# Two-layer graph network: edge weights in PSUM for the message multiply, and ScalarE builds the wide one-hots of 27 counted groups

**Trace summary.** The page is one execution under the profiler, slowest core; times in us unless marked ns, Lnnn a source line. Parts: engine busy times, 40 slices in busy tenths (PEclk is TensorE's granted clock), DMA queues, the critical chain, the costliest instruction groups (busy, mean ns, idle before and its releaser), DMA issues.

```text
span 1727.6 us, 28342 instructions
## 1 busy us (share of the span) xinstructions
PE 1330.0 (77%) x8020; PEld 822.1 (48%) x8020; DVE 1249.4 (72%) x2952; ACT 547.5 (32%) x1572; POOL 1252.6 (73%) x1277
## 2 busy tenths in 40 slices
PE   4266778777888888654798888788888888788886
PEld 3122333333333333333566666566656666566665
DVE  7578899898989898765775666566565666666563
ACT  3478333333311111222432322333223322333221
POOL 3377777777777777773777777777777777777774
PEclk8677798989989899755898999899998999999998
DMA  3333233333333233331332223322233222332221
GB/s 107 74 71 70 70 74 73 73 75 72 73 71 76 72 75 74 74 76 41 81 80 75 71 73 78 84 75 71 73 82 80 76 73 73 84 78 74 72 75 48
DMA packets 144216, 128.17 MB, mean 74 GB/s; under 512 B 54323, under 2 KB 122675, under 8 KB 144052
## 3 DMA queue, kind: packets, MB, share of 16 engines
q0 software_dynamic: 40192, 86.90, 20.7%
q1 hardware_dynamic: 103428, 39.31, 8.8%
q10 hardware_dynamic: 432, 0.07, 0.0%
HBM read 120.92 MB, written 5.22 MB: 73 GB/s over the span
## 4 chain that ended last, share of the span: by engine, by line
POOL 40%; issue 15%; DVE 8%; PE 4%; SPq 2%; DMA 1%; ACT 1%; DVEq 1%; POOLq 0%; ACTq 0%
POOL work L659 40%; DVE big L1133 5%; PE ps L1614 2%; SPq L538 1%; DVE big L1104 1%; SPq L536 1%; DVEq L1096 1%; DMA w_sb<-vtab 1%; PE ps L1577 1%; PE ps L1602 0%; SPq L534 0%; DVE work L1089 0%; ACT ohT L744 0%; PE ps L1584 0%; DVE keep L1078 0%
## 5 line engine op out<-in xcount | busy, mean ns | idle before, releaser
L659 POOL DMA_INDIRECT work<-table,src_i x706 | 686.0, 972 | 239.8 <-issue 215.0
L650 POOL DMA_INDIRECT work<-table,src_i x550 | 550.9, 1002 | 212.1 <-issue 167.4
L1731 PE MATMUL ps<-keep,work 128*128 128x384 bf16 x2525 | 454.9, 331 | 2.2 <-DVE work L1369 1.4
L1744 PE MATMUL ps<-work 128*128 128x128 f32 x1616 | 243.6, 314 | 143.5 <-DMA work<-table,src_i 137.1
L1614 PE MATMUL ps<-big 128*17 128x512 f32 x800 | 282.6, 671 | 66.4 <-DVE big L1133 61.9
L1731 PEld LDWEIGHTS ps<-keep,work 128*128 128x128 bf16 x2525 | 251.9, 103 | 148.9 <-issue 7.9
L1744 PEld LDWEIGHTS ps<-work 128*128 128x128 f32 x1616 | 228.8, 225 | 170.2 <-issue 168.2
L1133 DVE SCALAR_TENSOR_TENSOR big<-ps,big 128x512 f32<-128x512 f32 x400 | 272.3, 739 | 2.6 <-PE ps L1602 1.1
L1390 DVE TENSOR_TENSOR big<-big,ps 128x128 f32 x404 | 116.5, 288 | 203.1 <-PE ps L1744 161.8
L881 ACT ACTIVATE ohT<-typ_f,row_f 128x128 f32<-128x128 int32 x202 | 70.1, 394 | 399.1 <-PE ps L1719 382.6
L1369 DVE TENSOR_TENSOR work<-selfs,proj 128x640 bf16<-128x640 int16 x250 | 116.8, 488 | 50.4 <-PE ps L1731 45.2
(11 more groups left out here) (185 smaller groups left out, 1345.6 us busy)
## 6 DMA issues: line engine op xcount, KB each, us to landing
work<-table,src_i POOLq DMA_INDIRECT x1256
typ_f<-typ_r SPq DMA_DIRECT2D x202, 64.0 KB
dstb<-dst_r SPq DMA_DIRECT2D x138, 64.0 KB
w_sb<-vtab SPq DMA_DIRECT2D x552, 1.0 KB
dstb<-src_r SPq DMA_DIRECT2D x101, 64.0 KB
table<-big SPq DMA_DIRECT2D x5, 360.0 KB, 3.8
out<-work SPq DMA_DIRECT2D x25, 64.0 KB
table<-keep SPq DMA_DIRECT2D x23, 64.0 KB
```

What stands on the lines that cost most here:

```text
L650: nc.gpsimd.indirect_dma_start(out=g0[:, gi % SL, t, :], out_offset=None, in_=table0, in_offset=bass.IndirectOffsetOnAxis(ap=src_i[:, tile ...
L659: nc.gpsimd.indirect_dma_start(out=g1[:, s, t, :], out_offset=None, in_=table1, in_offset=bass.IndirectOffsetOnAxis(ap=src_i[:, gi * G + t ...
L1731: last = mm(cols((6 + s % 2) * 512, 3 * D), ohx[:, c % OHS, j, :], split[:, b].rearrange("p k c -> p (k c)"), start=(b == 0), stop=(b == N ...
L1744: last = mm(cols((2 + s % 2) * 512 + t // S1 * B * W1, B * W1), g1[:, s, t, :], sel1[:, s % 2, t].rearrange("p b w -> p (b w)"), start=(t ...
```

**Starting point.**

| what | value |
|---|---|
| measured time, median of 3 | 1733.47 us |
| the profiled execution's own time | 1729.32 us |
| its span | 1727.6 us |
| busy: PE, DVE, ACT, POOL | 1330.0, 1249.4, 547.5, 1252.6 us |
| first layer's gathers (L650), 550 of them | issued from 67.5 to 785.9 us |
| message multiply (L1089) on DVE | x69, 1292 ns each |
| first message multiply, last one | 83.7 us, 796.0 us |
| busy of 100 us, 300 to 400 us: PE, DVE, ACT, POOL | 78.40, 90.06, 34.87, 76.51 us |
| busy of 100 us, 600 to 700 us: PE, DVE, ACT, POOL | 87.91, 91.43, 19.80, 76.51 us |

**Reference program.**

```python
# N = 3125 nodes, E = 103125 edges (sorted by dst, a loop at every node), D = 128, H = 8 heads, C = 16
edge_index = jnp.stack([src, dst])
h = jnp.maximum(_layernorm(x, axis=-1), 0.0)
x = x + _L0_gnn_ref(h, edge_index, W, att_src, att_dst, bias)      # the first layer
h = jnp.maximum(_layernorm(x, axis=-1), 0.0)
x = x + _L1_gnn_ref(h, src, dst, edge_type_32, edge_weight1, ...)  # the second layer

# first layer
h = (x @ W).reshape(n, H, C)
e = jax.nn.leaky_relu(a_src[src] + a_dst[dst], 0.2)
ex = jnp.exp(e - m[dst])                     # m: largest e of the node
alpha = ex / segment_sum(ex, dst)[dst]
out = segment_sum(h[src] * alpha[:, :, None], dst).reshape(n, H * C) + bias
```

**Patch.** The tile `pt` moves from SBUF to the free columns of PSUM bank 0, behind the destination weights `ade`. Since both now share a bank, the matmuls that write the next turn's `ade` wait for the message multiply and not for the maximum before it. The wide one-hots (`rhs`, 4 x 500 elements for each group) of groups 37 to 63 are made by ScalarE, as relu(1 - (x - i)^2), and no longer by a comparison on VectorE; TensorE waits for ScalarE's semaphore there. In the dealing, a turn's room is carried over from turn to turn, it is 6.1 and not 6.3, and a count on ScalarE takes 0.8 of it instead of 1.9.

```diff
-    turns, at = [], 0
+    turns, at, room = [], 0, 8.3
     for t in range(NS):
-        room = 14.0 if t == 0 else 6.3
+        room += 6.1
         turns.append([])
         while at < len(todo) and room > 0:
             kind, i = todo[at]
-            room -= 1.9 if kind == "count" else 0.7
+            room -= 0.7 if kind == "product" else 1.9 if i < WINDOW_READY else 0.8
...
-        pt = sb("pt", [P, G, H])
...
         ade = bank(0, G * H)
+        pt = bank(0, G * H, G * H).rearrange("p (t h) -> p t h", t=G)
...
+            def high_one_hot(g):
+                act.wait_ge(s_cm, g - 1)
+                for j in range(S0):
+                    last = nc.scalar.activation(rhs[:, g % 2, j, :], iota16, ACT.Square, scale=-1.0,
+                                                bias=chi_f[:, g * S0 + j:g * S0 + j + 1])
+                last.then_inc(s_hsq, 1)
+                act.wait_ge(s_hsq, g - WINDOW_READY + 1)
+                nc.scalar.activation(rhs[:, g % 2], rhs[:, g % 2], ACT.Relu, scale=-1.0, bias=1.0).then_inc(s_rha, 1)
...
+                        if g >= high_of:
+                            high_one_hot(g)
+                            high_of = g + 1
...
+                        if g == high_of and g - 2 <= max(counts_of(t), default=-1):
+                            high_one_hot(g)
+                            high_of = g + 1
...
-                    in1=pt[:].unsqueeze(3).to_broadcast([P, G, H, HF]), op=ALU.mult).then_inc(s_msg, 1)
+                    in1=pt.unsqueeze(3).to_broadcast([P, G, H, HF]), op=ALU.mult).then_inc(s_msg, 1)
...
-                                high_one_hot(i)
+                                if i < WINDOW_READY:
+                                    high_one_hot(i)
...
                 if gi:
-                    pe.wait_ge(s_v0, gi)
+                    pe.wait_ge(s_msg, gi)
...
-                pe.wait_ge(s_rh, g + 1)
+                if g < WINDOW_READY:
+                    pe.wait_ge(s_rh, g + 1)
+                else:
+                    pe.wait_ge(s_rha, g - WINDOW_READY + 1)
```

More of the change, by code:

```diff
@@ L363, in build @@
         s_rh = sem("s_rh")
+        s_hsq = sem("s_hsq")
+        s_rha = sem("s_rha")
         s_cm = sem("s_cm")
@@ L813, in _ @@
                 one_hot_T(1)
-                ahead_of = LOS
+                ahead_of, high_of = LOS, WINDOW_READY
                 for t in range(NS):
@@ L1085, in message0 @@
                 dve.wait_ge(got0[s], gathered0(gi))
-                nc.vector.tensor_tensor(out=pt[:], in0=g0[:, s, :, ROWF:ROW0],
+                nc.vector.tensor_tensor(out=pt, in0=g0[:, s, :, ROWF:ROW0],
                                         in1=ade.rearrange("p (t h) -> p t h", t=G), op=ALU.max).then_inc(s_v0, 1)
```

**After the run.** Faster: a run takes 0.64% less time than it did.

| kernel | median | ratio to before, 95% interval |
|---|---|---|
| before (4 runs) | 1732.78 us | |
| after (4 runs) | 1719.49 us (1718.63 to 1725.64) | 0.9936 (0.9921 to 0.9952) |

The kernel is faster by 13.3 us by the medians and by about 11 by the ratio (0.0064 of 1733). So the two traces differ by 3.7 us only, and what follows looks for where turns gain and lose, not for the whole 13.3.

A forecast was written before the change was run, and what follows sets the result against it. The prediction took GpSimd's row gathers to bound the first layer. It summed 1733.5 - 30 (gather delays removed) + 4 (given back in turns after the products) = about 1708 us, range 1701 to 1722.

The forecast's parts named there:

- the multiply with both inputs in SBUF holds gathers up: First layer: VectorE's message multiply delays gathers from 0.95 to a mean 1.002 us; weights in PSUM should stop this.
- GpSimd sets the pace: First layer: GpSimd issues 550 gathers back to back, waiting for nobody, from 67.5 to 785.9 us.
- the 30 us: First layer: 550 gathers lose 0.055 us each; the change removes nearly all 30 us from the path.
- the ring: First layer: the ring of four gather groups absorbs some 30 us if Scalar falls behind.
- The turn that it reckoned with: First layer: a turn of eight gathers falls from about 10.25 us to 10.0.
- VectorE's relief: First layer: one-hots on Scalar free 39 us of VectorE, needed as turns shorten; the sum has no term for it.
- ScalarE costs about 111 us: Scalar's one-hots for 27 groups cost about 4.1 us each; about 80% busy in some 30 turns, may fall behind.
- the turns after the products give 2 to 4 us back: Turns after the products: bound by SyncE's loads and Scalar at about 10.9 us, slower than GpSimd; 2 to 4 us returned.

**Why the prediction was right about the gathers and twice too large in the sum.**

**What the kernel gained, and from what.** The change made the kernel 13.3 us faster (1732.78 to 1719.49; ratio 0.9936, 0.9921 to 0.9952). The main cause is relief of the chain of turns on VectorE, by one-hots moved to ScalarE and turns dealt anew, with the faster gathers needed to let it through. On top of the weights in PSUM alone (1740.5 us) the new dealing took the kernel to 1728.36 us and the one-hots on ScalarE to 1719.49, 21 us in all. No part gains as much alone: the weights in PSUM alone gave 1740.5 us, the one-hots on ScalarE alone 1738.74, the one-hots with the new dealing 1730.17, and the weights in PSUM with the new dealing 1728.36. Two bounds lie close together here, the gathers and the chain of turns, and lowering one shows only down to the other.

**That the multiply with both inputs in SBUF holds gathers up, and with one in PSUM does not: right.** The gathers' mean fell from 1002 to 949 ns, 28.9 us in all, against 30 forecast (the prediction took 0.055 us for each where its rows give 0.052, which is 28.6). In the trace of before, the 67 gathers that start under the multiply took 1364 ns on average, some 28 us more than undisturbed ones; in that of after, 64 such gathers took 947. The Trainium skill, in "SBUF — State Buffer", section "Who interferes with whom", says that a VectorE instruction with two SBUF inputs contends with a GpSimd instruction that reads SBUF, and one with at most one SBUF input, outside the 2-port modes, does not; the trace agrees, with 1.65 us for a gather under the multiply before and 0.94 us after.

**That GpSimd sets the pace, so that the 30 us come off the path: this step failed.** It was argued from gathers that never wait. But an engine that never waits may simply be ahead. In the kernel before, the multiply of a turn began 15 to 20 us after its last gather in most turns, and never sooner than 5.9 us; where gathers did bind (weights in SBUF, the rest as after, turns 60 to 68) it followed within 1.9 to 3.8 us, and VectorE waited for the rows. The pace was set by the chain of turns over VectorE and TensorE. Speeding up the gathers alone made the kernel 0.5% slower (1740.5 us): they ran ahead until the ring was full and waited 23.0 us for it. In the traces of before and after they ended 22.6 us sooner and the wait behind them grew from 24.8 to 44.0 us. The term was worth 10.7 us by the medians and not 30, and only once VectorE was relieved: with the relief and the weights still in SBUF (1730.17 us) the last multiply came 2.8 us behind the last gather. The turn that it reckoned with was off as well: eight gathers took 10.45 us before (718.4 us for 550) and not 10.25.

**That VectorE's relief only helps it to keep up, and so stands at nothing in the sum: this step failed too.** It was the relief and the new dealing that made the lead. Up to turn 60 VectorE was busy 29.2 us less, and with the weights in PSUM the two took the kernel from 1740.5 to 1719.49 us. The prediction had no word on what the dealing is worth, 12.1 us of that.

**That ScalarE costs about 111 us, runs at some 80% and is absorbed by the ring: size right, consequence wrong.** It took 118.1 us, and ScalarE was busy 76.88 of 100 us (200 to 300 us) and 80.57 (300 to 400). The ring decouples GpSimd; it does nothing for TensorE, which waits for ScalarE's copies and one-hots in program order, and VectorE behind it. VectorE's waits ahead of the turn's sums rose by 19.8 us up to turn 60, two thirds of the 29.2 us won. The lead over before, how much earlier a turn starts, went from 16.7 us at turn 20 to 4.1 at turn 40. With these one-hots left out the kernel took 1702.23 us, 17.3 us less.

**That the turns after the products give 2 to 4 us back: right in size, the reason at most in part.** The last eight turns took 80.0 us before, 10.0 each where the prediction had 10.9, and 84.0 after, though the rows had lain ready for over 20 us; the lead fell from 8.9 to 4.9 us. What was waited for there, in before (716 to 796 us), then in after (707.1 to 791.1 us):

```profile
ACT ohT L744 <- DMA w_sb<-vtab: 41.2, 7, 6.9
...
PE ps L1566 <- DVE pt L1086: 11.9, 5, 4.6
```

```profile
ACT ohT L746 <- DMA w_sb<-vtab: 41.2, 7, 6.8
...
PE ps L1584 <- DVE work L1106: 22.0, 6, 6.4
```

The first row of each is ScalarE's wait for the loads that SyncE issues: the same in both, so the loads do not tell the two apart. The second is TensorE's wait ahead of the next turn's destination weights, for the maximum before and for the multiply after. The later wait alone, put into the kernel before, cost about 3 us (1736.0 us, ratio 1.002, 1.0005 to 1.0036), and these eight turns took 81.8 us in its trace. What they would take without the loads wasn't tried.

**The number.** 1708 us was forecast and 1719.49 measured: inside the range, with about half the gain by the medians (13.3 of 25.5 us) and less than half by the ratio (11). The sum named one bound, took its whole saving, and had no line for the other. That the time lies in the range at all is partly luck: the saving named in the sum, alone, made the kernel slower (1740.5 us), and the gain came with the parts that stood in it at nothing.

**What to carry to other kernels.**

An engine that issues without a pause is not thereby the bound: measure how long its results lie before they are used. Where they lie longer than the latency of a transfer (some 2 us here), speeding it up gained nothing here until the consumers caught up. Where two bounds are close, a part that loses alone can win with another, so parts must be tried together too. Work moved to an engine with idle time is free only if the waits of the others for that engine's in-order stream don't grow; at 80% busy here they ate two thirds of it.

**What the runs showed that I had not expected.**

- Where the gathers were undisturbed, VectorE's comparisons were slower. Those of 500 int16 elements took 358 ns in the three runs with the weights in SBUF and the gathers' mean at 1002 to 1010 ns (before, the later wait alone, after with weights in SBUF), 363 ns in a fourth, and 369 to 376 ns in the four with gathers at 949 to 951 ns. Over 256 of them that is up to 4.5 us. In the run with the weights in PSUM alone, the 151 comparisons that start under a running gather took 402 ns on average, and the 103 under which a gather starts took 339. The same section of "SBUF — State Buffer" in the Trainium skill says, of VectorE's 2-port modes, that whoever issues first gets the shared pair of ports and the other fully blocks. The direction of these means agrees with that; that the comparisons ran in such a mode isn't shown, and no run here isolates it.
- The multiply itself hardly cares where its small input lies: 1292 ns with the weights in SBUF, 1287 in PSUM.
- With ScalarE's one-hots in place TensorE was granted 0.84 of its clock from 300 to 480 us, 0.91 with the same one-hots made by VectorE, for as many matmuls (777), and 0.96 with them left out.
